# A second bank for each mixer layer's last product, first-pair changes, and two row scatters moved by three steps

**Profiler page.** How to read it: one execution, slowest core, us unless ns; L and a number is a source line. 1 busy time by engine, 2 the same in 40 slices (tenths; PEclk the granted TensorE clock), 3 DMA queues, 4 the chain that set the end, 5 groups by cost and what they waited for, 6 DMA issues and landing times.

```text
span 1580.2 us, 39761 instructions
## 1 busy us (share of the span) xinstructions
PE 1547.0 (98%) x11469; PEld 1285.6 (81%) x11470; DVE 1031.3 (65%) x2918; ACT 931.6 (59%) x2131; POOL 875.1 (55%) x1095
## 2 busy tenths in 40 slices
PE   6999999999999999999999999999999999999997
PEld 2688777788778788778878877888778799999997
DVE  2467777777777777777777777777430137777775
ACT  4566666666666666666666666665433345555553
POOL 6556666666566666566666566662220016666665
PEclk9999999999999999999999999999999999999999
DMA  3001000001100001100001100001274323333332
GB/s 126 11 15 41 26 26 29 26 24 34 34 24 24 29 24 34 34 24 24 29 24 31 37 24 24 28 18 56 62 234 145 108 65 47 47 48 48 47 47 28
DMA packets 87842, 71.59 MB, mean 45 GB/s; under 512 B 10081, under 2 KB 79201, under 8 KB 87649
## 3 DMA queue, kind: packets, MB, share of 16 engines
q1 hardware_dynamic: 69328, 57.48, 12.5%
q0 software_dynamic: 17872, 13.01, 5.7%
q10 hardware_dynamic: 576, 0.27, 0.1%
HBM read 39.28 MB, written 32.10 MB: 45 GB/s over the span
## 4 chain that ended last, share of the span: by engine, by line
PE 94%; DVE 2%; POOL 1%; issue 1%; ACT 1%; DMA 0%; POOLq 0%; SPq 0%; ACTq 0%; DVEq 0%
PE side_ps L1023 21%; PE score_ps L1084 15%; PE side_ps L1053 7%; PE bank L1263 6%; PE score_ps L1263 6%; PE bank L1171 5%; PE bank L1104 5%; PE side_ps L1054 3%; PE bank L1118 3%; PE bank L1275 3%; PE side_ps L1275 3%; PE score_ps L1155 3%; PE side_ps L1155 3%; PE bank L1122 2%; PE bank L1105 2%; PE bank L1028 2%
## 5 line engine op out<-in xcount | busy, mean ns | idle before, releaser
L511 POOL TENSOR_TENSOR sq<-xl 128x374 f32<-128x374 f32 x256 | 206.4, 810 | 226.1 <-ACT xl L615 225.5
L865 DVE TENSOR_REDUCE neg_max<-score_ps 128x2 f32<-128x374 f32 x378 | 204.7, 542 | 155.9 <-PE score_ps L1084 152.2
L1084 PE MATMUL score_ps<-xnT,wide 128*128 128x187 f32 x1512 | 305.3, 324 | 0.0
L1084 PEld LDWEIGHTS score_ps<-xnT,wide 128*128 128x128 f32 x1512 | 244.3, 188 | 38.8 <-issue 0.6
L1023 PE MATMUL side_ps<-sq,w_out_c 128*128 128x374 f32 x496 | 206.0, 497 | 5.9 <-POOL sq L511 5.0
L615 ACT ACTIVATE xl<-side_ps,b_in_sb 128x374 f32<-128x374 f32 x248 | 142.1, 573 | 115.8 <-PE side_ps L1023 114.1
L551 POOL TENSOR_TENSOR z_sum<-z_sum,z 128x374 f32<-128x374 f32 x192 | 185.2, 977 | 41.6 <-ACT z L615 41.6
L781 DVE COPY wide<-side_ps 128x374 f32<-128x374 f32 x256 | 139.6, 545 | 104.6 <-PE side_ps L1054 98.5
L615 ACT ACTIVATE z<-side_ps,b_out_sb 128x374 f32<-128x374 f32 x248 | 142.5, 575 | 102.0 <-PE side_ps L1023 102.0
L587 POOL DMA_INDIRECT out_rows<-h_raw,tile_ids x76 | 118.3, 1557 | 78.9 <-DVE h_raw L997 65.4
L650 ACT ACTIVATE wide<-score_ps,neg_max 128x187 f32<-128x187 f32 x378 | 136.5, 415 | 42.1 <-DVE neg_max L865 42.1
(11 more groups left out here) (174 smaller groups left out, 3261.1 us busy)
## 6 DMA issues: line engine op xcount, KB each, us to landing
xin<-in_xT SPq DMA_DIRECT2D x32, 374.0 KB, 3.1
z<-sorted_rows SPq DMA_DIRECT2D x101, 66.0 KB, 1.8
xn2T_store<-xn2T SPq DMA_DIRECT2D x32, 187.0 KB, 2.9
sq<-xn2T_store SPq DMA_DIRECT2D x31, 192.0 KB, 2.5
h_store<-rows SPq DMA_DIRECT2D x32, 128.0 KB
wide<-in_w SPq DMA_DIRECT2D x16, 256.0 KB, 3.7
w_sb<-in_w SPq DMA_DIRECT2D x1, 2048.0 KB, 9.3
h_store<-rows SPq DMA_DIRECT2D x32, 59.0 KB
```

The costliest lines, as they stand in the source:

```text
L511: gp.tensor_tensor(sq[i][:, h, :], xl[i][:, h, :], xl[i][:, h, :], ALU.mult).then_inc(s["squared"], 1)
L865: dve.tensor_reduce(neg_max[0:score_rows(n), n % 4, :], scores_in(c, n), AX.X, ALU.max, negate=True)\
L1084: v = pe.matmul(out[:, t, :], q, xnT[p][:, half * HALF:half * HALF + TOK], start=True, stop=True)
```

**Timings so far.**

| what | us |
|---|---|
| median of 3 runs | 1582.59 (1582.54 to 1582.65) |
| profiled execution, its own time | 1582.0 |
| its span | 1580.2 |
| TensorE busy in the span | 1547.0 |
| TensorE busy from 0 to 60 us | 43.17 |
| TensorE busy from 600 to 800 us | 199.90 |
| first product of the mixer starts, after a wait for the load of `xin` | 5.71 |
| GpSimd, the square of one 128x374 half, mean | 0.810 |
| GpSimd, one row scatter, mean | 1.027 |
| layer 3's first product (u = 13) starts in two iterations | 619.96 and 654.10 |
| an outer product starts, and the query product behind it | 625.15 and 625.78 |

**Task.**

```python
def mixer(X, W_in, b_in, W_out, b_out, core_diag):      # 4 layers
    z_list = [tanh(abs(core_diag[0]) * X * X)]
    for i in range(4):
        X = tanh(X @ W_in[i] + b_in[i])
        z = abs(core_diag[i + 1]) * X * X
        z_list.append(tanh(z @ W_out[i] + b_out[i]))
    out = mean(z_list)                                   # over the 5 terms
    return mean of each two neighbouring frames of out   # 374 -> 187 rows

h = mixer(x)
h = h + attention(layernorm(h), Q, V)                    # 8 heads, scores x Q_h x^T, softmax
h = h + ffn(layernorm(h), ...)                           # top 1 of 8 experts, and a shared expert
```

**Modification.** In pairs 2 and later the product u = 3, 7, 11 and 15 goes into `pv_ps`, the bank in which the attention's weighted sums are collected, and the next layer's first product waits for one tanh fewer. Waits are added on both sides of that bank. In pairs 0 and 1 VectorE makes the squares in place of GpSimd. Pair 0's queries 1, 3 and 5 go into another bank, and its `normed_T` moves from step 5 to 6. The first load is split. Of three row scatters on GpSimd's queue in step 7 two move to step 10.

```diff
         def mix_bank(a, u):
 
-            return pT0_ps if isinstance(a, int) and a < 2 and u % 2 else mix_ps
+            if isinstance(a, int) and a < 2:
+                return pT0_ps if u % 2 else mix_ps
+            return pv_ps if u % 4 == 3 else mix_ps
+
+        def query_bank(b, j):
+
+            return pT1_ps if isinstance(b, int) and b == 0 and j in (1, 3, 5) else b_ps
 
         def mix_free(a, u):
 
-            return a * 16 + u - (1 if isinstance(a, int) and a < 2 and u > 0 else 0)
+            if isinstance(a, int) and a < 2:
+                return a * 16 + u - (u > 0)
+            return a * 16 + u - (3 if u % 4 == 3 else u % 4 == 0)
...
-            sp.dma_start(w_in_sb[:, :, :], w_in).then_inc(s["mixer_weights"], 16)
-            sp.dma_start(xin[:, :, :], xT[:, 0:2 * FRAMES].rearrange("p (a n) -> p a n", a=2)).then_inc(s["xin_loaded"], 16)
+            sp.dma_start(w_in_sb[:, 0, :], w_in[:, 0, :]).then_inc(s["first_weights"], 16)
+            sp.dma_start(xin[:, 0, :], xT[:, 0:FRAMES]).then_inc(s["first_half"], 16)
+            sp.dma_start(xin[:, 1, :], xT[:, FRAMES:2 * FRAMES]).then_inc(s["xin_loaded"], 16)
+            sp.dma_start(w_in_sb[:, 1:LAYERS, :], w_in[:, 1:LAYERS, :]).then_inc(s["mixer_weights"], 16)
...
-                    if runs(a) and m == 0:
+                    if runs(a) and m == 0 and not squared_by_dve(a):
                         square(a, i, 0)
...
-                        for t in range(RT):
-                            gp.indirect_dma_start(sorted_rows,
-                                                  bass.IndirectOffsetOnAxis(ap=place_i[par][:, t:t + 1], axis=0),
-                                                  rows[par][:, t, 0:IDW], None, bounds_check=E * CAP - 1,
-                                                  oob_is_err=False).then_inc(scattered[par], 16)
+                        scatter_rows(0, par)
+                    if n == 10 and runs(e):
+                        for t in range(1, RT):
+                            scatter_rows(t, par)
...
+            def square(a, i, h):
+
+                dve.wait_ge(s["mix_act"], a * 16 + 4 * i + h + 1)
+                dve.tensor_tensor(sq[i][:, h, :], xl[i][:, h, :], xl[i][:, h, :], ALU.mult).then_inc(s["squared"], 1)
...
+                    if m == 0 and squared_by_dve(a):
+                        square(a, hp, 0)
+                        square(a, hp, 1)
...
                 wait(pe, s["mix_act"], mix_free(a, u))
+                if u % 4 == 3 and not (isinstance(a, int) and a < 2):
+                    wait(pe, s["oT_ok"], {3: a * 2 - 5, 7: a * 2 - 4, 11: a * 2 - 4, 15: a * 2 - 3}[u])
...
-                    wait(pe, s["qx_ok"], b * 8 + j)
+                    wait(pe, s["qx_ok"], b * 8 + j - (1 if isinstance(b, int) and b == 0 and j < 7 else 0))
...
-            def weighted(q, g, p):
+            def weighted(q, g, p, a):
 
                 wait(pe, s["xv_ok"], q + 1)
                 wait(pe, s["pTA_ok"], q * 4 + 2 * g + 2)
                 wait(pe, s["pTB_ok"], (q * 4 + 2 * g + 2) * 2)
                 wait(pe, s["oT_ok"], q * 2 + g)
+                if runs(a):
+                    wait(pe, s["mix_act"], a * 16 + (12 if g == 0 else 4))
+                else:
+                    pe.wait_ge(s["mix_act"], PAIRS * 16)
...
-                    if n == 5 and runs(b):
+                    if runs(b) and n == (6 if isinstance(b, int) and b == 0 else 5):
                         normed_T(b)
```

More of the change, by code:

```diff
@@ L124, in tiles, with squared_by_dve @@
         step(t, t % LISTED, t // LISTED)
+def squared_by_dve(pair):
+    return isinstance(pair, int) and 0 <= pair < 2
 def has(tile):
@@ L327, in tower @@
         s = {n: sem(n) for n in (
-            "mixer_weights", "biases", "core_loaded", "attn_weights", "expert_weights", "shared_weights",
+            "first_weights", "first_half", "mixer_weights", "biases", "core_loaded", "attn_weights", "expert_weights", "shared_weights",
             "filled", "dummy_rows",
@@ L511, in square, with scatter_rows @@
                 gp.tensor_tensor(sq[i][:, h, :], xl[i][:, h, :], xl[i][:, h, :], ALU.mult).then_inc(s["squared"], 1)
+            def scatter_rows(t, par):
+                gp.indirect_dma_start(sorted_rows, bass.IndirectOffsetOnAxis(ap=place_i[par][:, t:t + 1], axis=0),
+                                      rows[par][:, t, 0:IDW], None, bounds_check=E * CAP - 1,
+                                      oob_is_err=False).then_inc(scattered[par], 16)
             def step(it, par):
@@ L528, in step @@
                         wait(gp, s["z0_act"], a * 2)
+                        if isinstance(a, int) and a == 0:
+                            gp.wait_ge(s["first_half"], 16)
                         for h in range(2):
@@ L779, in qx_copy @@
                 wait(dve, s["qx_mm"], b * 8 + j + 1)
-                src = b_ps[:, 0:COLS].rearrange("p (b n) -> p b n", b=2)
+                src = query_bank(b, j)[:, 0:COLS].rearrange("p (b n) -> p b n", b=2)
                 dve.tensor_copy(qx[p][:, j // 2, :, HALF * (j % 2):HALF * (j % 2) + HALF], src).then_inc(s["qx_ok"], 1)
@@ L851, in step @@
             def step(it, par):
-                b, c, d, e = it + 1, it, it - 1, it - 2
+                a, b, c, d, e = it + 2, it + 1, it, it - 1, it - 2
                 for n in range(STEPS):
@@ L1008, in _ @@
         def _(pe):
-            pe.wait_ge(s["mixer_weights"], 16)
+            pe.wait_ge(s["first_weights"], 16)
             def mixer(a, u):
@@ L1019, in mixer @@
                 else:
-                    if i == 0:
+                    if isinstance(a, int) and (a, u) == (0, 0):
+                        pe.wait_ge(s["first_half"], 16)
+                    elif i == 0:
                         wait(pe, s["xin_loaded"], a * 16 + 16)
+                    if isinstance(a, int) and (a, u) == (0, 4):
+                        pe.wait_ge(s["mixer_weights"], 16)
                     w, rhs = w_in_sb, (xin if i == 0 else xl[i - 1])
@@ L1049, in queries @@
                 else:
-                    wait(pe, s["qx_ok"], b * 8 + j)
-                out = b_ps[:, 0:COLS].rearrange("p (b n) -> p b n", b=2)
+                    wait(pe, s["qx_ok"], b * 8 + j - (1 if isinstance(b, int) and b == 0 and j < 7 else 0))
+                out = query_bank(b, j)[:, 0:COLS].rearrange("p (b n) -> p b n", b=2)
                 tail, main = (128, 0) if j % 2 == 0 else (0, M1)
@@ L1205, in step @@
                     if n == 3 and runs(d):
-                        weighted(d, 1, 1 - par)
+                        weighted(d, 1, 1 - par, a)
                     if n == 6 and runs(d):
@@ L1209, in step @@
                         heads_T(d, 1)
+                    if n == 7 and isinstance(b, int) and b == 0:
+                        queries(b, 0, 1 - par)
                     if n >= 7 and runs(b):
@@ L1212, in step @@
                     if n == 9 and runs(c):
-                        weighted(c, 0, par)
+                        weighted(c, 0, par, a)
                     if m < 2 and runs(a):
                         mixer(a, 4 * hp + 1 + m)
-                    if n == 5 and runs(b):
+                    if runs(b) and n == (6 if isinstance(b, int) and b == 0 else 5):
                         normed_T(b)
-                    if n in (6, 9) and runs(b):
-                        queries(b, 0 if n == 6 else 4, 1 - par)
+                    if n == 6 and runs(b) and not (isinstance(b, int) and b == 0):
+                        queries(b, 0, 1 - par)
+                    if n == 9 and runs(b):
+                        queries(b, 4, 1 - par)
                     if m == 2 and runs(c):
```

**Forecast.** TensorE was taken to bound the pipeline. Savings of 14 us (bank), 2 us (scatters) and 7 us (pairs 0 and 1) sum to 23 us; part turning into other waits, the likeliest was 1563 us, range 1551 to 1576.

**Effect.** The kernel now needs 1.6% less time.

The changed kernel takes 1556.95 us (median of 3, 1556.81 to 1557.31) against 1582.59 us: 25.6 us less, a ratio of 0.9838 with a 95% interval of 0.9816 to 0.9861.

A forecast was written before the change was run, and what follows sets the result against it.

The forecast's parts named there:

- the tanh waits at the layer ends: Mixer products on TensorE: a second bank saves 0.48 us in each of 30 iterations, 14 us, with 0.28 at u = 8.
- The estimate of 0.20 us for u = 3, 7 and 11: These products wait for the tanh just before them; together 0.20 us an iteration, part of the 14 us.
- No new wait from the shared bank: Tanhs and copies that the shared bank must wait for end over half a microsecond early, so no new wait.
- The scatters: Moved scatters bring the second norm's factor, VectorE's row scaling and query copies forward, and later delay z additions: 2 us.
- the 7 us forecast: Pairs 0 and 1: 5.6 us from squares on VectorE, about 1.4 from the split load and the queries' bank.
- The 0.7 us a layer: Pairs 0 and 1: VectorE squares take some 0.5 us instead of 0.81 and queue behind no z addition; eight layers, 5.6 us.
- The discount for new waits: Whole kernel: part of the summed 23 us turns into other waits, so the likeliest time is 1563 us.
- The way to the other side: Step 10 scatters delay squares and z additions; outer products wait 0.9 us in 30 iterations, 27 us, giving 1587; slower: 0.04.

**Why the prediction was right, and where it was not.**

**The main cause: the tanh waits at the layer ends.** Most of the 25.6 us comes from TensorE no longer waiting for ScalarE's tanh around the last product of a layer. The prediction read from the kernel before that u = 8 waits for the tanh of u = 7 and loses 0.28 us, that u = 3, 7 and 11 lose 0.20 together, and that a second bank gives 14 us back. This held. With the second bank alone the kernel took 1568.36 us against 1582.93: 14.6 us less, where the whole change brought 25.6. Put in place for u = 7 alone it still brought 10.2 us (1572.04 us), and an iteration went from 34.11 to 33.75 us. The estimate of 0.20 us for u = 3, 7 and 11 measured 0.24. Read start to start in the full change, u = 8 gained 0.27 us and all products of the mixer 0.54. The pauses were hard to see: from 600 to 800 us TensorE counts as busy for 199.90 us before and 200.00 after, and yet an iteration takes 0.78 us less. The Trainium skill, "Perfetto Trace Analysis", section "Matmuls", says that independent matmul groups should rotate through different PSUM banks so that emptying one overlaps the next group's work; this case's trace agrees, with u = 8 starting at 627.20 while the tanh of u = 7 runs to 627.32.

**No new wait from the shared bank.** The prediction said that the weighted sums and the four products would not hold each other up, as the copies and tanhs end over half a microsecond early. This held: the distances around the weighted sums are the same before and after (636.31 to 637.72 and 620.91 to 622.32, 1.41 us each), and behind each of the four products the next start comes 0.63 us later, as behind an undisturbed one.

**The scatters were mis-sized, with half of the mechanism missing.** The prediction gave their move 2 us and said that it brings the norm's factor and the work behind it forward. With the scatters alone moved the kernel took 1576.03 us, 6.9 us less. The factor did come forward, set against the start of product u = 13: it was ready 0.76 us ahead of it before and 2.44 us in the changed kernel. But the row scaling started only 0.12 us earlier by that measure, since VectorE had other work until then (before, its copy ended at 619.21 and the factor was ready at 619.20). What changed is how long the scaling takes. Three of them took 2.73 us while GpSimd made its z additions (619.19 to 621.11), 1.40 us in the changed kernel, where the additions follow the earlier factor and end at 604.44, 0.3 us into it, and a square takes their place beside one scaling, and 0.86 us where a wait kept all of GpSimd's work apart. TensorE's query product 5 waits for a copy that VectorE makes behind the scaling, and that was 0.27 us in each iteration. With that wait as the only edit and no scatter moved, the kernel took 1580.94 us, 2.0 us less: the pause at query product 5 was gone, but GpSimd's squares came later and u = 14 paused in its place. So the value of the move is that the additions run before the scaling, one scaling in place of three meets an instruction of GpSimd, and the squares stay early. The Trainium skill, "SBUF — State Buffer", section "Who interferes with whom", states that VectorE in a 2-port mode and GpSimd take turns for a shared pair of ports, a whole instruction at a time. By that rule, the trace agrees: a scaling of 128x128 takes 0.34 us in the median with the additions kept apart and 0.92 us in the kernel before, where three in a row took 1.02, 1.02 and 0.85 us beside GpSimd instructions of 0.98, 0.97 and 0.80 us. Which of VectorE's modes ran is not seen in any row here.

**Pairs 0 and 1 brought less than the 7 us forecast.** That was 0.7 us in each of eight layers for the squares on VectorE, and 1.4 us for the load and the queries' bank. Alone, these changes gave 4.2 us (1578.70 us, interval of the ratio 0.9961 to 0.9986, which is 2.2 to 6.2 us). The 0.7 us a layer did not come out. Pair 1's first product came 2.9 us earlier (26.40 to 23.55), which looks like four layers of 0.7 us, but 0.55 us of it is the load (first product at 5.16 in place of 5.71), and 1.3 us lies between pair 0's fourth and seventh product (4.35 us apart before, 3.06 after), where three products stood with 1.45 us each before and with 0.79 to 0.90 us after. That leaves 1.0 us, some 0.25 us a layer. Whether the change made those products short is open: with only the second bank put in, where these pairs are as before, two of the three were short as well. And a square on VectorE took 0.55 us, close to the forecast, where GpSimd was at rest, but up to 1.18 us beside GpSimd's z additions. GpSimd, freed of the squares, could still slow them.

Pair 1 gave back most of its share, at a step that the prediction did not have: the first norm's row scaling on VectorE, for which TensorE's transposes wait. It was slow before too (2.02 us for three, beside GpSimd), but TensorE spent most of that time in a wait of 1.79 us for a square and in the product behind it, so the scaling cost it only 0.32 us. With the squares early it cost 1.95 us, in one piece. With GpSimd's z additions held back behind it, the scaling took 0.86 us in place of 2.19, the wait was 0.62 us, and the kernel took 1553.83 us. There pair 2's first product started 6.8 us earlier than in the kernel before (51.10 to 44.30), but that this is close to the 7 us is luck, as the 1.3 us of shorter products and 0.4 us of the second bank are in it.

**The discount for new waits was not needed.** The prediction summed 23 us and took 3.4 off. The three parts alone add up to 25.7 us and the whole gave 25.6, so no loss between them shows, though the part of the first pairs is uncertain by 2 us either way. The miss of 6 us against 1563 us is 4.9 us at the scatters, 3.4 at this discount and 0.6 at the bank, less 2.8 at the first pairs. That the total came as near as this is in part luck: terms that were too small and one that was too large offset each other.

**The way to the other side did not occur.** It was that scatters in step 10 delay the squares at the turn of an iteration. They end by 611.80 and the square for u = 2 runs from 613.66 to 614.48, while u = 2 starts at 616.34, 1.9 us later.

**What to carry to other kernels.**

Where the bound engine looks busy for 99.95% of a stretch, compare distances between starts with those of an undisturbed instruction of the same shape; the few places that differ are the ones that a second buffer pays for, and here one product of four carried 70% of it. Before a slow elementwise instruction is put down to late inputs, look at what the neighbour engine runs at the same time: moving other work by a few steps can part the two. Holding one engine back to avoid the overlap only pays if its own later results have time to spare. And a wait that goes may uncover the next one: look at what else ends at nearly the same time.

**What was not expected of the hardware.**

The same start ran at different granted clocks. In the kernel before and in the one with only the scatters moved, pairs 0 and 1 are the same instructions, but the clock from 35 to 40 us was 1.00 and 0.58, and from 40 to 45 us 1.00 and 0.74; pair 2's first product started at 51.10 and 52.91 us. These are windows of the kernel with moved scatters:

```profile
30.00:35.00 5.00, 3.67 (x13) 1.58 (x11) 0.99 (x6) 2.83 (x6) 3.15 (x6) 1.00 0.28 77
35.00:40.00 5.00, 3.53 (x8) 2.26 (x9) 2.02 (x3) 0.90 (x3) 3.24 (x4) 0.58 0.01 2
40.00:45.00 5.00, 4.36 (x14) 2.57 (x14) 1.10 (x2) 1.66 (x4) 1.62 (x2) 0.74 0.00 0
```

In both, TensorE paused several times for one to two microseconds ahead of it, and in one of them the clock fell. In the changed kernel's trace it fell too (0.68), behind the wait of 1.95 us, but with the first load and pairs 0 and 1 changed alone it stayed at 1.00 behind a wait of 1.96 us. So 1 to 2 us of the first pairs' gain varies from one execution to another; the six runs of that last kernel spread over 4.4 us (1576.72 to 1581.10). What decides it within one kernel was not tried.
